# Cross-attention and expert layer on one core: the last step of a softmax sum moves to VectorE, score tile and maxima change places

## The chip, the cores and the metric

The kernel runs on one core of a Trainium2 chip. A core has TensorE (PE in the profile; PEld is its weight loading), VectorE (DVE), ScalarE (ACT), GpSimd (POOL) and the queue SyncE (SP) that issues transfers. The metric is the device time of one launch in microseconds (us); lower is better.

## The reference

Two batches of 512 tokens with 128 features attend, in 16 heads of 64, to 154 context rows and to themselves (666 keys, taken in six tiles of 128, of which the first two overlap). The result, through `Wo`, is added to the tokens, and a routed layer of 16 experts (four chosen per token) plus one shared expert follows. Cut to the part that the change touches:

```python
sim = jnp.einsum('bhqd,bhfd->bhqf', q, k)
sim = sim - jax.lax.stop_gradient(jnp.max(sim, axis=-1, keepdims=True))
sim = jnp.where(kv_mask, sim, -jnp.inf)
alphas = jax.nn.softmax(sim, axis=-1)
out = jnp.einsum('bhqf,bhfd->bhqd', alphas, v)
out = out.transpose(0, 2, 1, 3).reshape(b, q_len, INNER)
return out @ Wo
```

## The kernel before

The attention is cut into 16 units: a unit is one pair of heads of one batch, all 512 queries and six key tiles (`KT = 6`). Units are numbered 0 to 15 and use two sets of buffers in turn (`par`). Each engine has its own instruction stream, written out by hand, and semaphores are the only link between the streams; every engine runs strictly in the order of its stream.

In one turn of the loop TensorE works on three units at once. In the order of its stream, with the lines of the profile:

- `project_k`, `project_v`, `project_q` (L928 to L930, L946): keys and queries of unit u+1, values of unit u.
- `project_out` (L1018) of unit u-2, and `max_rows` (L967), which transposes the row maxima of unit u. It waits for `joined`, which VectorE's `join` (L658) gives.
- `weigh_values` (L989) of unit u-1: six steps j of probabilities times values. Steps 0 to 4 come first, then `denominators` (L999), which needs the finished sum `SUM` of the probabilities, then step 5.
- `score_tiles`: six score tiles of unit u (L979, two PSUM buffers in turn, so that tile n waits for the exponential of tile n-2), and between them eight `max_scores` products (L953) of unit u+1, numbered 0 to 7, also in two buffers in turn, so that product n waits until VectorE has reduced product n-2 (`next_max`). Product 1 writes where the last unit's weighted values lie and so waits for `on_done`.

ScalarE makes the six exponentials (L419) into `PR`. GpSimd adds the six tiles of `PR` in five steps of 128x1024 elements (L348, then L353 four times) into `SUM`, and ahead of them the low part `wq_lo` of a weight (L333). VectorE makes low parts of keys and queries (`KL`, `QL`), adds the projected output (`add_out`), inverts the denominators (`invert`, L629 to L633), scales the values (`norm_out`, L640), reduces the eight products (`maxima`, L649) and joins them (L658).

The last unit has its own code. There VectorE also takes statistics of the tokens of batch 0 (`token_stats`), waits for ScalarE's square root, and normalises them (`token_norm`, L698); TensorE transposes them back (`turn_back`, L866) behind the value products of unit 14, and goes on with the score tiles of unit 15. The routing of the experts hangs on this chain. The `expert_weights_low` products of GpSimd (L359) and `inputs_low` (L339) prepare low parts that are needed later.

Of the kernel before, what the change touches and what calls it, by code (L numbers as in the profile page):

```python
# [10 lines left out]
ALU = mybir.AluOpType  # L11
# [36 lines left out]
def build(nc, ctx, xt, xT, cx, mask, maskT, lngb, wqkv, wo, gate_w, gate_b, w1, w3, w2, ws2, ident, sel, own, out):  # L48
# [241 lines left out]
    @block.gpsimd  # L290
    def _(pool):
        nc.gpsimd.memset(eps[:, :], EPS).then_inc(pre_pool, 1)
        nc.gpsimd.memset(c_tok[0:RW, :, 1, :], 0.0).then_inc(pre_pool, 1)
        nc.gpsimd.memset(mcol_u8[:, :, :], 0).then_inc(pre_pool, 1)

        nc.gpsimd.memset(low4[:, :, :], 1.0).then_inc(pre_pool, 1)

        nc.gpsimd.memset(again[:, :, :], 1.0).then_inc(pre_pool, 1)
        nc.gpsimd.memset(nmw[:, :, :, :], 0.0).then_inc(pre_pool, 1)
        nc.gpsimd.memset(KR[:, :].bitcast(F32), 0.0).then_inc(pre_pool, 1)  # L300
        pool.wait_ge(pre_pool, PREP_POOL)
        nc.gpsimd.memset(ones[:, :], 1.0).then_inc(pre_pool, 1)
        nc.gpsimd.memset(again[:, :, 0:1], 0.0).then_inc(pre_pool, 1)
        nc.gpsimd.affine_select(out=low4[:, :, :], in_=low4[:, :, :], compare_op=ALU.is_gt, fill=0.0, base=0,
                                pattern=[[1, GROUPS], [-1, GROUPS]], channel_multiplier=0).then_inc(pre_pool, 1)

        pool.wait_ge(pre_pool, PREP_POOL + 3)
        for h in range(2):
            nc.gpsimd.memset(KR[DH * h:DH * h + 1, :].bitcast(F32), 1.0).then_inc(pre_pool, 1)

        pool.wait_ge(pre_pool, POOL_DONE)

        pool.wait_ge(ld_m, 16)
        nc.gpsimd.tensor_copy(valid[:, :, RW:], mrow_u8[:, :, 0:P]).then_inc(mask_ready, 1)
        nc.gpsimd.tensor_copy(valid[:, :, 0:REM], mrow_u8[:, :, P:]).then_inc(mask_ready, 1)
        nc.gpsimd.memset(valid[:, :, REM:RW], 0.0).then_inc(mask_ready, 1)

        pool.wait_ge(mask_ready, 3)
        nc.gpsimd.tensor_scalar(lat0[:, :, :], valid[:, :, :], -1.0, 1.0, ALU.mult, ALU.add).then_inc(mask_ready, 1)
        pool.wait_ge(ld_mT, 16 * 2)  # L320
        nc.gpsimd.tensor_scalar(kbias[:, :, :], mcol_u8[:, :, :], -1.0, BIG, ALU.add, ALU.mult).then_inc(bias_ready, 1)

        def latents_normed(level):

            pool.wait_ge(rsd_ready, level + 1)
            for src, rows, k in lat[1]:
                nc.gpsimd.tensor_scalar(src, src, mv[0:rows, 1, k, 0:1], sd[0:rows, 1, k:k + 1],
                                        ALU.subtract, ALU.mult).then_inc(pool_normed, 1)

        def weights_low(u):  # L330

            pool.wait_ge(wq_high, u)
            nc.gpsimd.tensor_tensor(wq_lo[:, :, :], wqk[:, :, :], wq_hi[:, :, :].bitcast(F32), ALU.subtract)\  # L333
                .then_inc(wq_low, 1)

        def inputs_low(b):

            pool.wait_ge(kv_high, b + 1)
            nc.gpsimd.tensor_tensor(kv_lo[:, b, :], kvT[:, b, :], kv_hi[:, b, :].bitcast(F32), ALU.subtract)\  # L339
                .then_inc(kv_low, 1)  # L340

        def sums(u, par, split=True, tiles=KT):
            s, pr = SUM[par], PR[par]
            if split:
                weights_low(u + 2)

            pool.wait_ge(exp_done, u * STU + 2)
            nc.gpsimd.tensor_tensor(s[:, :, :], pr[:, 0], pr[:, 1], ALU.add).then_inc(sum_step if tiles > 2 else sum_done, 1)  # L348
            for t in range(2, tiles):

                pool.wait_ge(exp_done, u * STU + t + 1)
                pool.wait_ge(sum_step, u * (KT - 2) + t - 1)
                nc.gpsimd.tensor_tensor(s[:, :, :], s[:, :, :], pr[:, t], ALU.add)\  # L353
                    .then_inc(sum_step if t < tiles - 1 else sum_done, 1)

        def expert_weights_low(k, w):

            pool.wait_ge(w13_high, k + 1)
            nc.gpsimd.tensor_tensor(w13_lo[:, k, :], w[:, :], w13_hi[:, k, :].bitcast(F32), ALU.subtract)\  # L359
                .then_inc(w13_low, 1)  # L360

        latents_normed(0)
        inputs_low(0)
        weights_low(1)
        latents_normed(1)
        sums(0, 0)
        expert_weights_low(0, w1s)
        sums(1, 1)
        expert_weights_low(1, w3s)
        inputs_low(1)  # L370
        with pool.Fori(1, PAIRS - 1) as i:
            sums(2 * i, 0)
            sums(2 * i + 1, 1)
        sums(UNITS - 2, 0, split=False)

        pool.wait_ge(comb_done, 1)
        sums(UNITS - 1, 1, split=False, tiles=LAST_SUMS)


    @block.scalar  # L380
# [158 lines left out]
    def _(dve):  # L539
# [86 lines left out]
        def invert(u):  # L626
# [6 lines left out]
            nc.vector.transpose(rden[:, :].rearrange("p (j a) -> p j a", a=32),  # L633
                                dinv[:, :].unsqueeze(2).broadcast_to([P, S // 32, 32])).then_inc(rden_done, 1)

        def norm_out(u):

            dve.wait_ge(rden_done, u + 1)
            dve.wait_ge(pv_done, u + 1)
            nc.vector.tensor_tensor(on[:, :], value_bank(u), rden[:, :], ALU.mult).then_inc(on_done, 1)  # L640
# [24 lines left out]
        def unit(u, par, pb=None, prev=True):  # L665
            other = 1 - par
            k_low(u + 1, other)
            q_low(u + 1, other)
            if pb is not None:
                add_out(u - 2, pb)  # L670
            elif prev:

                dve.wait_ge(pre_pe, 4)
                dve.wait_ge(kv_ready, 3)
                context_turned(1, right[0][:, 0:RW + P])
            if prev:
                invert(u - 1)
                norm_out(u - 1)
            else:

                dve.wait_ge(pre_pe, 3)
                latents_turned(1, left[1])
            maxima(u + 1, range(2 * QT))
            join(u + 1)
# [134 lines left out]
        token_stats(0)  # L819
        add_out(UNITS - 3, 1)  # L820
        token_norm(0)
        invert(UNITS - 2)
        norm_out(UNITS - 2)
        tokens_low(0)
# [32 lines left out]
    def _(pe):  # L857
# [99 lines left out]
        def next_max(u, par, ns):  # L957
            for n in ns:

                pe.wait_ge(max_done, u * 2 * QT + n - 1)  # L960
                max_scores(u, par, n)
# [55 lines left out]
            pe.wait_ge(on_done, u + 1)  # L1017
            nc.tensor.matmul(out_bank(u), wop[:, :], on[:, :], start=True, stop=True).then_inc(wo_done, 1)  # L1018

        FIRST_J, LAST_J = range(KT - 1), range(KT - 1, KT)  # L1020

        def unit(u, par, nb, vb, prev_out=True):
            other = 1 - par
# [23 lines left out]
        def score_tiles(u, par, prev=True, prev_out=True):  # L1047
# [6 lines left out]
            elif prev:  # L1054

                pe.wait_ge(kv_ready, 4)
            max_scores(u + 1, other, 0)

            pe.wait_ge(k_lo, u + 2)
            pe.wait_ge(rows_out, u + 1)  # L1060
            score_tile(u, par, 0)

            pe.wait_ge(v_out, u + 1)
            score_tile(u, par, 1)
# [3 lines left out]
            else:  # L1068

                pe.wait_ge(kv_ready, 3)  # L1070
            max_scores(u + 1, other, 1)
            score_tile(u, par, 2)
            next_max(u + 1, other, (2, 3))
            score_tile(u, par, 3)
            next_max(u + 1, other, (4,))
            score_tile(u, par, 4)
# [176 lines left out]
```

## Time and profile before

| What | Value |
|---|---|
| Median of 3 runs | 376.23 us (376.23 to 376.58) |
| The profiled execution's own time | 377.92 us |
| Its span (first to last instruction) | 376.2 us |
| TensorE busy | 351.3 us, 93% |
| VectorE busy | 257.5 us, 68% |
| ScalarE busy | 177.5 us, 47% |
| GpSimd busy | 214.0 us, 57% |
| Mean granted TensorE clock | 0.995 of full speed |

The profiled execution lies 1.7 us above its span; the timed runs have no profiler in them. Matmuls overlap, so a busy TensorE is not one without pauses: pauses are read from the distance between the starts of instructions.

### The profile page before, as it was taken

Reading aid. Unit: us, or ns where it says so; the run is one execution under the profiler, and the core shown is the slowest. Engines: PE = TensorE matmul, PEld = TensorE weight load, DVE = VectorE, ACT = ScalarE, POOL = GpSimd, SP = SyncE. Lnnn points to the kernel's source line nnn. Section 1 sums busy time; section 2 is a strip of 40 time slices with the busy share of each in tenths; the row PEclk is TensorE's granted clock in tenths of the full one; section 3 lists DMA queues with packets and bytes.
Section 4 is the critical chain, followed back from the end, with each engine's and each line's share of the span. In section 5 each row is a group of like instructions: output and inputs, shape, how many; then the busy total and the mean of one; then the engine's idle time right before and its main releaser. Section 6 shows DMA issues by size and latency. Waiting matters only on the chain.

```text
span 376.2 us, 5741 instructions
## 1 busy us (share of the span) xinstructions
PE 351.3 (93%) x2105; PEld 212.9 (57%) x2105; DVE 257.5 (68%) x440; ACT 177.5 (47%) x224; POOL 214.0 (57%) x126
## 2 busy tenths in 40 slices
PE   0689999999999999999999999999999999799995
PEld 0367574747474747474747465656565554366551
DVE  5877885848484848484849494857576763578564
ACT  2247573727272727272737273636354654047320
POOL 3355979876676758584949494949493906100000
PEclk9999999999999999999999999999999999899999
DMA  6510000000000000000000000000000001500061
GB/s 174 174 34 16 7 16 14 17 28 2 28 2 28 2 28 5 24 9 21 9 21 12 19 16 14 16 14 14 2 14 2 7 2 50 186 2 0 32 205 49
DMA packets 13696, 12.32 MB, mean 33 GB/s; under 512 B 2260, under 2 KB 10952, under 8 KB 13672
## 3 DMA queue, kind: packets, MB, share of 16 engines
q1 hardware_dynamic: 13384, 11.92, 10.3%
q8 instruction: 17, 0.28, 0.3%
q10 hardware_dynamic: 288, 0.07, 0.1%
q14 instruction: 7, 0.06, 0.0%
HBM read 11.39 MB, written 0.59 MB: 32 GB/s over the span
## 4 chain that ended last, share of the span: by engine, by line
PE 82%; DVE 6%; ACT 5%; SPq 2%; DMA 2%; issue 1%; DVEq 0%
PE psS L979 21%; PE psX L989 21%; PE psX L953 6%; PE psS L946 6%; ACT PR L419 5%; PE psX L999 4%; PE psX L1018 3%; PE psS L923 3%; SPq L282 2%; PE psS L928 2%; PE psX L967 2%; DVE nm L649 2%; PE psX L910 1%; PE psS L989 1%; PE psX L912 1%
## 5 line engine op out<-in xcount | busy, mean ns | idle before, releaser
L353 POOL TENSOR_TENSOR SUM<-SUM,PR 128x1024 f32<-128x1024 f32 x62 | 147.2, 2374 | 5.8
L649 DVE TENSOR_REDUCE nm<-psX 128x2 f32<-128x672 f32 x128 | 104.6, 853 | 17.0 <-PE psX L953 15.8
L348 POOL TENSOR_TENSOR SUM<-PR 128x1024 f32<-128x1024 f32 x16 | 38.4, 2399 | 83.4 <-ACT PR L419 71.2
L989 PE MATMUL psX<-PR,V 128*64 128x512 f32 x360 | 83.2, 596 | 0.0
L419 ACT ACTIVATE PR<-psS,kbias 128x1024 f32<-128x1024 f32 x32 | 33.9, 1113 | 93.0 <-PE psS L979 92.9
L419 ACT ACTIVATE PR<-psS 128x1024 f32<-128x1024 f32 x64 | 65.5, 1027 | 12.5 <-PE psS L979 11.5
L629 DVE STREAM_TRANSPOSE dturn<-psX 128x512 f32<-128x512 f32 x15 | 10.8, 717 | 62.8 <-PE psX L999 62.8
L989 PEld LDWEIGHTS psX<-PR,V 128*64 128x64 f32 x360 | 24.6, 137 | 45.2 <-issue 45.2
L953 PE MATMUL psX<-KH,QH 64*128 64x336 f32 x256 | 41.5, 358 | 2.3 <-ACT KH L408 0.9
L979 PE MATMUL psS<-QH,KH 64*128 64x512 f32 x192 | 40.1, 413 | 2.2 <-ACT PR L419 0.2
L953 PEld LDWEIGHTS psX<-KH,QH 64*128 64x128 f32 x256 | 24.2, 186 | 27.0 <-issue 13.7
L979 PE MATMUL psS<-QR,KR 64*128 64x512 f32 x192 | 38.2, 391 | 0.0
L979 PE MATMUL psS<-QH,KL 64*128 64x512 f32 x192 | 38.1, 390 | 0.0
L979 PE MATMUL psS<-QL,KH 64*128 64x512 f32 x192 | 38.0, 390 | 0.0
L658 DVE TENSOR_TENSOR nmw<-nm 128x8 f32<-128x8 f32 x16 | 27.3, 1707 | 0.6
L522 ACT ACTIVATE sil<-psX 128x512 f32<-128x512 f32 (+1 forms) x18 | 10.7, 597 | 31.7 <-PE psX L912 31.7
L946 PE MATMUL psS<-wv,kvT 128*128 128x128 f32 x192 | 25.4, 285 | 0.0
L946 PEld LDWEIGHTS psS<-wv,kvT 128*128 128x128 f32 x192 | 24.6, 200 | 0.8 <-issue 0.8
L979 PEld LDWEIGHTS psS<-QH,KH 64*128 64x128 f32 x192 | 18.2, 184 | 10.5 <-ACT PR L419 8.1
L910 PE MATMUL psX<-x_hi,w_hi 128*128 128x512 f32 (+1 forms) x36 | 19.0, 527 | 2.8 <-DVE psS L801 2.5
L979 PEld LDWEIGHTS psS<-QR,KR 64*128 64x128 f32 x192 | 18.3, 184 | 4.0
L979 PEld LDWEIGHTS psS<-QH,KL 64*128 64x128 f32 x192 | 18.2, 184 | 4.0
(183 smaller groups left out, 483.5 us busy)
## 6 DMA issues: line engine op xcount, KB each, us to landing
PR<-comb_rows SPq DMA_DIRECT2D x32, 128.0 KB, 2.9
wqk<-in_wqkv SPq DMA_DIRECT2D x16, 128.0 KB, 2.0
wv<-in_wqkv SPq DMA_DIRECT2D x16, 64.0 KB, 1.8
wop<-in_wo SPq DMA_DIRECT2D x16, 64.0 KB, 1.7
w1s<-in_w SPq DMA_DIRECT2D x1, 544.0 KB, 5.1
w3s<-in_w SPq DMA_DIRECT2D x1, 544.0 KB, 7.8
x_tok<-in_xt SPq DMA_DIRECT2D x2, 256.0 KB, 3.5
acc<-in_xT SPq DMA_DIRECT2D x1, 512.0 KB, 8.4
```

The lines of the kernel that those rows point to most:

```text
L348: nc.gpsimd.tensor_tensor(s[:, :, :], pr[:, 0], pr[:, 1], ALU.add).then_inc(sum_step if tiles > 2 else sum_done, 1)
L353: nc.gpsimd.tensor_tensor(s[:, :, :], s[:, :, :], pr[:, t], ALU.add)\
L419: nc.scalar.activation(PR[par][:, n, :, :].rearrange("p h s -> p (h s)"), psS[n % 2][:, :], ACT.Exp, scale=SCALE, **bias)\
L649: nc.vector.tensor_reduce(nm2[:, n // 2, n % 2, :], psX[n % 2][:, :].rearrange("p (h n) -> p h n", h=2)[:, :, 0:HALF], AX.X, ALU.max, nega ...
L658: nc.vector.tensor_tensor(nmw[:, :, :, 0], nm2[:, :, 0, :], nm2[:, :, 1, :], ALU.min).then_inc(joined, 1)
L910: nc.tensor.matmul(dst, w13_hi[:, k, cols], x2_hi[:, b, :], start=True, stop=False)
L923: nc.tensor.matmul(sum_bank(b), w2s[0:rows, c, :], h_tile(g)[0:rows, :], start=first, stop=last)\
L946: last = nc.tensor.matmul(psS[1][:, P * t:P * t + P], kvT[:, b, at:at + P], wv[:, :], start=True, stop=True)
L953: last = nc.tensor.matmul(psX[n % 2][:, 512 * h:512 * h + HALF], QH[par][r, P * t:P * t + P], KH[par][r, HALF * a:HALF * a + HALF], start= ...
L979: last = nc.tensor.matmul(psS[n % 2][:, 512 * h:512 * h + S], k[r, :], q[r, :], start=j == 0, stop=j == len(parts) - 1)
L989: last = nc.tensor.matmul(value_bank(u)[cols, :], V[par][:, j, cols], PR[par][:, j, h, :], start=j == 0, stop=j == KT - 1)
L999: last = nc.tensor.matmul(den_bank(u)[DH * h:DH * h + DH, :], ones[:, :], SUM[par][:, h, :], start=True, stop=True)
```

## The change

GpSimd now adds five of the six probability tiles (four steps), and VectorE adds the sixth (`last_sum`, a new function), placed after `add_out` in the loop and after `token_norm` in the last unit. GpSimd's `wq_lo` now waits for VectorE's step (`next_weights_low`), and three low parts at the start wait for `on_done`. On TensorE `denominators` stands after three value steps instead of five, score tile 0 stands ahead of maximum product 0, and product 2 ahead of score tile 2. The last unit keeps its GpSimd sums of four tiles.

```diff
+        def next_weights_low(u):
+
+            pool.wait_ge(sum_done, u + 1)
+            weights_low(u + 3)
...
         sums(0, 0)
+        next_weights_low(0)
+        pool.wait_ge(on_done, 1)
         expert_weights_low(0, w1s)
...
+        def last_sum(u, par):
+
+            dve.wait_ge(exp_done, u * STU + STU)
+            dve.wait_ge(sum_step, (u + 1) * (KT - 2))
+            nc.vector.tensor_tensor(SUM[par][:, :, :], SUM[par][:, :, :], PR[par][:, KT - 1], ALU.add).then_inc(sum_done, 1)
...
                 add_out(u - 2, pb)
-            elif prev:
+            if prev:
+                last_sum(u - 1, other)
+            if prev and pb is None:
...
         token_norm(0)
+        last_sum(UNITS - 2, 0)
         invert(UNITS - 2)
...
-        FIRST_J, LAST_J = range(KT - 1), range(KT - 1, KT)
+        FIRST_J, LAST_J = range(KT // 2), range(KT // 2, KT)
...
-            max_scores(u + 1, other, 0)
-
             pe.wait_ge(k_lo, u + 2)
             pe.wait_ge(rows_out, u + 1)
             score_tile(u, par, 0)
+            max_scores(u + 1, other, 0)
...
             max_scores(u + 1, other, 1)
+            next_max(u + 1, other, (2,))
             score_tile(u, par, 2)
-            next_max(u + 1, other, (2, 3))
+            next_max(u + 1, other, (3,))
```

On TensorE, in a unit of the loop, from the transposed maxima (`nmw`) over the value steps (`PR,V`, two instructions a step) and the denominators (`SUM,ones`) to the third score tile, before:

```order
L967 MATMUL psX<-idf,nmw 128x128 x4
L989 MATMUL psX<-PR,V 64x512 x10
L999 MATMUL psX<-SUM,ones 64x512 x2
L989 MATMUL psX<-PR,V 64x512 x2
L953 MATMUL psX<-KH,QH 128x336 x2
L979 MATMUL psS<-QH,KH 128x512 x2
L979 MATMUL psS<-QL,KH 128x512 x2
L979 MATMUL psS<-QH,KL 128x512 x2
L979 MATMUL psS<-QR,KR 128x512 x2
```

and with the change, where the same lines have moved by 27:

```order
L994 MATMUL psX<-idf,nmw 128x128 x4
L1016 MATMUL psX<-PR,V 64x512 x6
L1026 MATMUL psX<-SUM,ones 64x512 x2
L1016 MATMUL psX<-PR,V 64x512 x6
L1006 MATMUL psS<-QH,KH 128x512 x2
L1006 MATMUL psS<-QL,KH 128x512 x2
L1006 MATMUL psS<-QH,KL 128x512 x2
L1006 MATMUL psS<-QR,KR 128x512 x2
L980 MATMUL psX<-KH,QH 128x336 x2
```

The denominators stand two value steps earlier, and the maximum product (`KH,QH` into `psX`) has gone behind the first score tile.

On VectorE, in a unit of the loop of the change, from the low parts of keys and queries to the scaled values:

```order
L641 TENSOR_TENSOR KL<-psS,KH 128x672
L635 TENSOR_TENSOR QL<-psX,QH 128x512
L687 TENSOR_TENSOR acc<-acc,psX 128x512
L658 TENSOR_TENSOR SUM<-SUM,PR 128x1024
L647 STREAM_TRANSPOSE dturn<-psX 128x512
L649 RECIPROCAL dinv<-dturn 128x16
L651 STREAM_TRANSPOSE rden<-dinv 128x512
L664 TENSOR_TENSOR on<-psX,rden 128x512
```

The fourth row is new; the others stood in this order before.

On VectorE in the last unit of the change, from the join of unit 15's maxima over the token statistics to the scaled values of unit 14:

```order
L682 TENSOR_TENSOR nmw<-nm 128x8
L572 BN_STATS stats<-psX 128x6 x4
L575 BN_AGGR mv<-stats 128x2 x4
L687 TENSOR_TENSOR acc<-acc,psX 128x512
L722 RECIPROCAL sd<-sd 128x4
L724 TENSOR_SCALAR x2n<-psX,mv,sd 128x128 x4
L658 TENSOR_TENSOR SUM<-SUM,PR 128x1024
L647 STREAM_TRANSPOSE dturn<-psX 128x512
```

Here the new sum stands behind the six instructions of the token statistics and the normalisation.

## Rows read from the trace of the kernel before

**Rows 1.** The page's busy time by engine: us, share of the span, instructions.

```profile
PE 351.3 (93%) x2105; PEld 212.9 (57%) x2105; DVE 257.5 (68%) x440; ACT 177.5 (47%) x224; POOL 214.0 (57%) x126
```

**Rows 2.** Waits: engine, tile, line, releaser, total us, times, longest us.

```profile
PEld psS L979 <- ACT PR L419: 8.1, 17, 0.6
```

**Rows 3.** Timeline of TensorE in a unit: start us, duration us, instruction.

```profile
157.37 0.42 PE L953 MATMUL psX<-KH,QH 64*128 64x336 f32 x2
...
159.94 0.51 PE L979 MATMUL psS<-QH,KH 64*128 64x512 f32 x2
...
160.97 0.48 PE L953 MATMUL psX<-KH,QH 64*128 64x336 f32 x4
...
169.51 4.51 PE L989 MATMUL psX<-PR,V 128*64 128x512 f32 x20
...
173.85 1.03 PE L999 MATMUL psX<-SUM,ones 128*64 128x512 f32 x4
...
174.71 1.03 PE L989 MATMUL psX<-PR,V 128*64 128x512 f32 x4
...
175.67 0.42 PE L953 MATMUL psX<-KH,QH 64*128 64x336 f32 x2
```

**Rows 4.** Timeline of ScalarE, GpSimd and VectorE in the same unit.

```profile
158.77 2.12 ACT L419 ACTIVATE PR<-psS,kbias 128x1024 f32<-128x1024 f32 x2 [6.54 <-PE psS L979]
...
160.97 2.40 POOL L348 TENSOR_TENSOR SUM<-PR 128x1024 f32<-128x1024 f32 x1 [5.39 <-ACT PR L419]
...
161.33 3.32 DVE L649 TENSOR_REDUCE nm<-psX 128x2 f32<-128x672 f32 x4 [0.62 <-PE psX L953]
...
163.45 9.72 POOL L353 TENSOR_TENSOR SUM<-SUM,PR 128x1024 f32<-128x1024 f32 x4
...
166.54 1.79 DVE L658 TENSOR_TENSOR nmw<-nm 128x8 f32<-128x8 f32 x1
```

**Rows 5.** Groups of instructions by form: VectorE's sums with both inputs in SBUF.

```profile
L813 DVE TENSOR_TENSOR SUM<-SUM,PR 128x512 f32<-128x512 f32 x4 | 2.7, 684 | 0.0
...
L756 DVE TENSOR_TENSOR more<-sm_,top 128x64 f32<-128x64 f32 x2 | 0.5, 226 | 0.1
```

**Rows 6.** Timeline: where units 0, 1 and 14 open, and engines in unit 0.

```profile
27.83 0.17 DVE L658 TENSOR_TENSOR nmw<-nm 128x8 f32<-128x8 f32 x1
...
29.45 0.42 PE L953 MATMUL psX<-KH,QH 64*128 64x336 f32 x2 [0.51 <-DVE QL L617]
...
33.15 2.40 POOL L348 TENSOR_TENSOR SUM<-PR 128x1024 f32<-128x1024 f32 x1 [2.44 <-ACT PR L419]
35.69 9.99 POOL L353 TENSOR_TENSOR SUM<-SUM,PR 128x1024 f32<-128x1024 f32 x4
...
47.68 0.42 PE L953 MATMUL psX<-KH,QH 64*128 64x336 f32 x2
...
285.42 0.42 PE L953 MATMUL psX<-KH,QH 64*128 64x336 f32 x2
```

**Rows 7.** Timeline of the last unit: TensorE, VectorE and ScalarE.

```profile
297.09 4.51 PE L989 MATMUL psX<-PR,V 128*64 128x512 f32 x20
...
299.90 1.37 DVE L698 TENSOR_SCALAR x2n<-psX,mv,sd 128x128 f32<-128x128 f32 x4
...
303.45 0.66 PE L866 MATMUL psX<-idf,x2n 128*128 128x128 f32 x4
304.04 0.50 PE L979 MATMUL psS<-QH,KH 64*128 64x512 f32 x2
...
305.28 2.12 ACT L419 ACTIVATE PR<-psS,kbias 128x1024 f32<-128x1024 f32 x2
```

**Rows 8.** TensorE's longest late pause; busy time by stretch (PE, PEld, DVE, ACT, POOL, granted clock).

```profile
326.55 0.76 PE L910 MATMUL psX<-x_hi,w_hi 128*128 128x512 f32 x1 [2.54 <-DVE psS L801]
...
322.90:326.30 3.40, 1.12 (x6) 0.14 (x2) 2.17 (x4) 0.00 (x0) 0.00 (x0) 1.00 0.61 202
326.40:329.70 3.30, 3.15 (x7) 2.12 (x8) 2.89 (x6) 0.21 (x1) 0.00 (x0) 0.50 0.44 130
```

More of the change, by code:

```diff
@@ L340, in inputs_low, with sums @@
                 .then_inc(kv_low, 1)
-        def sums(u, par, split=True, tiles=KT):
+        def sums(u, par, tiles=KT - 1, whole=False):
             s, pr = SUM[par], PR[par]
-            if split:
-                weights_low(u + 2)
             pool.wait_ge(exp_done, u * STU + 2)
-            nc.gpsimd.tensor_tensor(s[:, :, :], pr[:, 0], pr[:, 1], ALU.add).then_inc(sum_step if tiles > 2 else sum_done, 1)
+            nc.gpsimd.tensor_tensor(s[:, :, :], pr[:, 0], pr[:, 1], ALU.add)\
+                .then_inc(sum_done if whole and tiles == 2 else sum_step, 1)
             for t in range(2, tiles):
@@ L353, in sums @@
                 nc.gpsimd.tensor_tensor(s[:, :, :], s[:, :, :], pr[:, t], ALU.add)\
-                    .then_inc(sum_step if t < tiles - 1 else sum_done, 1)
+                    .then_inc(sum_done if whole and t == tiles - 1 else sum_step, 1)
+        def next_weights_low(u):
+            pool.wait_ge(sum_done, u + 1)
+            weights_low(u + 3)
         def expert_weights_low(k, w):
@@ L365, in _ @@
         latents_normed(1)
+        weights_low(2)
         sums(0, 0)
+        next_weights_low(0)
+        pool.wait_ge(on_done, 1)
         expert_weights_low(0, w1s)
         sums(1, 1)
+        next_weights_low(1)
+        pool.wait_ge(on_done, 2)
         expert_weights_low(1, w3s)
+        sums(2, 0)
+        next_weights_low(2)
+        pool.wait_ge(on_done, 3)
         inputs_low(1)
-        with pool.Fori(1, PAIRS - 1) as i:
+        sums(3, 1)
+        next_weights_low(3)
+        with pool.Fori(2, PAIRS - 2) as i:
             sums(2 * i, 0)
+            next_weights_low(2 * i)
             sums(2 * i + 1, 1)
-        sums(UNITS - 2, 0, split=False)
+            next_weights_low(2 * i + 1)
+        sums(UNITS - 4, 0)
+        next_weights_low(UNITS - 4)
+        sums(UNITS - 3, 1)
+        sums(UNITS - 2, 0)
         pool.wait_ge(comb_done, 1)
-        sums(UNITS - 1, 1, split=False, tiles=LAST_SUMS)
+        sums(UNITS - 1, 1, tiles=LAST_SUMS, whole=True)
     @block.scalar
```

## The prediction

> **What bounds the kernel now.** I read the page first: TensorE is busy 93% of the span [rows 1], so a gain has to come out of TensorE's pauses or out of a chain that makes it wait. Then the list of waits: in 17 cases the weight load of a score tile stands idle for ScalarE's exponential, 8.1 us together or 0.48 each [rows 2]. That is idle time of weight loading, and only a part of it reaches the matmuls.
>
> Then the timeline of one unit. A unit opens with its first maximum product, at 157.37 and again at 175.67, and the third score tile starts 2.57 us after the opening, late by the exponential [rows 3]. Between units 1 and 14 lie 285.42 - 47.68 = 237.74 us [rows 6], 13 turns of 18.29. GpSimd starts its first sum at 160.97 and ends its last at 163.45 + 9.72 = 173.17; the denominators start at 173.85 [rows 3, 4]. So GpSimd's five sums were done 0.7 us before TensorE came for them: they did not bind, but there was little room.
>
> In the last unit the order is another: VectorE normalises the tokens until 299.90 + 1.37 = 301.27 and TensorE turns them back at 303.45, behind the value steps that began at 297.09 [rows 7].
>
> **The change, part by part.**
>
> *VectorE's step.* The trace has no sum of 128x1024 on VectorE. The nearest rows are 684 ns for 512 columns and 226 ns for 64, both with two inputs in SBUF [rows 5]: 1.02 ns a column, so 0.684 + 512 x 0.00102 = 1.21 us. The bounds: twice the 512-column row, 1.37, and that row with 512 columns at no more than half the slope, 0.95. I take 1.21, since the two rows lie on one line with the form in question. There is one danger: with GpSimd idle, VectorE's small join takes 0.17 us [rows 6], with GpSimd summing it takes 1.79 and ends at 168.33, where GpSimd's step ends (160.97 + 2.48 + 2 x 2.43 = 168.31) [rows 4]. A sum of VectorE that met a running GpSimd step would wait up to 2.4 us. Here GpSimd's next instruction (`wq_lo`) waits for this very sum, and in the last unit GpSimd waits for the routing, so I charge nothing for it.
>
> *The chain through GpSimd and VectorE, per unit.* It runs from a unit's opening to the next one's, and with the denominators two steps earlier it has less room. Where a score tile stands first, its exponential starts 305.28 - 304.04 = 1.24 us later, as the last unit shows [rows 7]; two exponentials take 2.12; GpSimd starts 160.97 - 160.89 = 0.08 behind them; four sums take 163.45 - 160.97 = 2.48 and three quarters of 9.72, 7.29, so 9.77 [rows 4]. Then two handovers, GpSimd to VectorE and VectorE to TensorE, 0.1 each, near that 0.08; the sum, 1.21; the denominators, 174.71 - 173.85 = 0.86; two value steps of (173.85 - 169.51)/5 = 0.87 and the last one with the passage to the next unit, 175.67 - 174.71 = 0.96 [rows 3]. Together 1.24 + 2.12 + 0.08 + 9.77 + 0.20 + 1.21 + 0.86 + 2.70 = 18.18 us.
>
> *TensorE's own pace.* With product 0 behind tile 0 and product 2 ahead of tile 2, more work stands in front of the third tile, so the wait for the exponential shrinks; at most 0.48 per unit goes [rows 2]. But product 2 needs the reduction of product 0, which now comes later. The product follows tile 0, about 1.0 us behind the opening, about as long as the tile at 159.94 has until the product at 160.97; a reduction starts 161.33 - 160.97 = 0.36 behind its product and takes 3.32/4 = 0.83 [rows 3, 4]; product 2 follows at about 2.3 and tile 2 cannot start before about 2.4, against 2.57. I take 0.2 of the 0.48, which makes 18.09. The chain above, 18.18, is the longer: TensorE reaches the denominators about 0.1 too early and waits there. The turn falls by 18.29 - 18.18 = 0.11, and 13 turns give **1.4 us**. The inversion also starts earlier; that has no price of its own, because the scaled values wait for the last value step in any case.
>
> *The first units.* From unit 0 to unit 1 there were 47.68 - 29.45 = 18.23 us. GpSimd began at 33.15 and its steps are slower there: 2.54 and three quarters of 9.99 [rows 6]. With a start 0.1 earlier (the first tile waits for the copied row maxima, so the exchange gives less there), 33.05 + 10.03 + 0.20 + 1.21 + 0.86 + 2.70 = 48.05: **0.4 us lost**. The low parts of the expert weights, now behind `on_done`, run before GpSimd's next sum: I count nothing, since unit 1's exponentials end about 3.4 us after its opening, the scaled values about 0.8 after it, and such a part of 1088 columns takes about 2.5 by the 2.40 for 1024 [rows 4]. Without that cover the first sum would slip by what is over.
>
> *The last unit.* Here VectorE's sum stands behind `token_norm`, which waits for a square root of ScalarE. Measured from the opening of unit 14, the normalisation ended at 301.27 - 285.42 = 15.85 [rows 6, 7]; I take 15.65, since the maxima end some 0.2 earlier. The sum takes 1.21 and the handover 0.1: the denominators cannot start before 16.96. TensorE began the value steps at 297.09 - 285.42 = 11.67, so 11.47 now, and three steps end at 14.1: it stands idle for some 2.8 us. Then 0.86 + 2.70: the tokens turn back at 20.52 instead of 303.45 - 285.42 = 18.03. That is **2.5 us lost**, and behind it, in TensorE's own stream, stand the score tiles, the routing and the expert layer, so nothing hides it.
>
> *The clock.* Behind TensorE's longest late pause, 2.54 us, the granted clock was 0.50 for the stretch from 326.40 to 329.70, after 1.00 before it [rows 8]: 1.2 instead of 2.4 GHz. The new pause of 2.8 us is as long, and dense matmuls follow it. Half of 3.3 us is 1.65; some of the low stretch may lie inside the pause, so I take **1.4 us**; the bounds are 0 and 1.65. The Trainium skill, "TensorE: Matmul & The Clock Gate", section "HAM oscillation — how this bites in real kernels", warns of idle gaps longer than this one; by it the clock would stay up and the time would be that of the second case below, but this trace shows a fall behind 2.54 us, and I go by the trace.
>
> **The sum.** -1.4 + 0.4 + 2.5 + 1.4 = +2.9 us. Against the profiled execution's own 377.92 (1.7 of it around its span) that makes 380.8 under the profiler; the median of the timed runs is 376.23, so I forecast 379.1, slower by 0.8%. Differences below 0.2%, 0.75 us, can hardly be told from none.
>
> **The rivals.**
> - *The pause in the last unit, but no fall of the clock*: -1.4 + 0.4 + 2.5 = +1.5, 377.7. For it: the only pause with a fall is one case, and the new one may be cut differently. Against it: it is longer.
> - *TensorE's own pace decides in the loop*: if VectorE's sum takes 0.95 or the handovers nothing, the chain drops under 18.09, and TensorE could lose up to the full 0.48. At 18.03 the 13 turns give 3.4 us; with 0.3 lost at the start, 2.5 at the end and no fall of the clock that is -0.6, 375.6, just about no change; with a turn of 18.0 it is faster. Against it: the two rows that price the sum agree.
> - *The other sign: the pause in the last unit is swallowed later.* TensorE stands idle for 2.54 us ahead of the expert layer, waiting for VectorE [rows 8]. If what VectorE does there hung on something that the new pause does not delay, the 2.5 us would come back there, with its clock stretch: 376.23 - 1.4 + 0.4 = 375.2, faster. It decides from the point where more than 1.8 us of the 2.5 is absorbed. Against it: VectorE's inversion there waits for TensorE's own last denominators.
> - *VectorE's sum is dearer*: at 1.37 or with longer handovers the turn is 18.34 or more; 0.05 x 13 = 0.7 lost instead of 1.4 won gives 381.2 with the clock.
>
> **How the numbers follow.** Forecast 0.43 (its own range 378.0 to 380.2); no fall of the clock 0.21; TensorE's pace 0.15; the pause swallowed 0.13; a dearer sum 0.08. The range is 375.4 to 380.3: it leaves out the far ends of the third and fourth case and most of the last. Slower: nearly all of the first (0.43), most of the second (0.15) and the last (0.08), 0.66 less a little for errors that all share, so 0.63. Faster: the fourth with 0.12 and 0.06 of the third, 0.18. Within 0.2%: the rest, 0.19.
>
> **What would show it.** In the loop: turns of 18.18, the denominators beginning right behind a VectorE sum of 1.21 us, the third score tile without its wait. At the start of unit 1: 48.05. In the last unit: an idle TensorE of some 2.8 us ahead of the denominators, with VectorE's sum as the releaser, and a granted clock of 0.5 behind it. The forecast is wrong if the sum of unit 14 comes before TensorE does, if the turn falls under 18.0 or stays at 18.29, or if the clock holds.

## The result, and the profile after the change

The changed kernel takes 382.39 us (median of 4 runs, 380.83 to 383.81) against 376.40 for the kernel before on the same chip (4 runs, 376.23 to 377.40): a ratio of 1.0153, interval 1.0108 to 1.0197. Six runs on another chip, beside 11 of the kernel before, gave 382.07 against 376.97, 1.0146 [1.0113, 1.0179]. It is slower, as forecast, but by twice the forecast's 0.8%, and the time lies above the range, which ended at 380.3. The ratios here and below leave out runs more than 1.5% above the fastest of their kernel, one of experiment 1 (384.6) and one of experiment 2 (380.98).

Three parts of the profile's page of the changed kernel: busy time by engine, the chain of work that ended last, by engine, and two groups of instructions (busy us, mean ns of one, idle us ahead and its releaser).

```profile
PE 354.1 (93%) x2105; PEld 213.9 (56%) x2105; DVE 278.4 (73%) x455; ACT 178.7 (47%) x224; POOL 179.2 (47%) x111
...
PE 71%; POOL 14%; DVE 8%; ACT 4%; issue 2%; DMA 1%; POOLq 0%; DVEq 0%
...
L658 DVE TENSOR_TENSOR SUM<-SUM,PR 128x1024 f32<-128x1024 f32 x15 | 18.4, 1225 | 8.1 <-POOL SUM L351 8.1
...
L333 POOL TENSOR_TENSOR wq_lo<-wqk,wq_hi 128x256 fp32r<-128x256 f32 x15 | 10.9, 728 | 23.2 <-DVE SUM L658 18.1
```

Against [rows 1] GpSimd lost 34.8 us of work (214.0 to 179.2) and VectorE gained 20.9, and TensorE's share stands at 93% as before. The share of GpSimd in the chain that ended last, 14%, is the thing to notice. In the kernel before the same row of the page has no GpSimd in it:

```profile
PE 82%; DVE 6%; ACT 5%; SPq 2%; DMA 2%; issue 1%; DVEq 0%
```

GpSimd does a sum less in each unit, and is nevertheless on the path now.

One unit in the middle, in the timelines of its four engines (start, duration, instruction; the unit opens with its first score tile, at 158.69 and again at 176.98). It answers to [rows 3, 4].

```profile
158.69 0.50 PE L1006 MATMUL psS<-QH,KH 64*128 64x512 f32 x2
...
159.72 0.32 PE L980 MATMUL psX<-KH,QH 64*128 64x336 f32 x2
...
159.93 2.20 ACT L437 ACTIVATE PR<-psS,kbias 128x1024 f32<-128x1024 f32 x2 [6.62 <-PE psS L1006]
...
160.57 0.40 PE L1006 MATMUL psS<-QR,KR 64*128 64x512 f32 x2
...
162.21 2.40 POOL L345 TENSOR_TENSOR SUM<-PR 128x1024 f32<-128x1024 f32 x1 [6.36 <-ACT PR L437]
...
164.69 7.30 POOL L351 TENSOR_TENSOR SUM<-SUM,PR 128x1024 f32<-128x1024 f32 x3
...
170.58 2.79 PE L1016 MATMUL psX<-PR,V 128*64 128x512 f32 x12
...
172.02 1.22 DVE L658 TENSOR_TENSOR SUM<-SUM,PR 128x1024 f32<-128x1024 f32 x1 [0.50 <-POOL SUM L351]
173.39 1.08 PE L1026 MATMUL psX<-SUM,ones 128*64 128x512 f32 x4
174.27 2.77 PE L1016 MATMUL psX<-PR,V 128*64 128x512 f32 x12
176.98 0.50 PE L1006 MATMUL psS<-QH,KH 64*128 64x512 f32 x2
```

The turn is 176.98 - 158.69 = 18.29, what it was before. The three value steps start at 170.58, which is 11.89 after the opening and 0.25 earlier than before (169.51 - 157.37 = 12.14 in [rows 3]); TensorE gained that. It gives it back at the denominators: VectorE's sum ends at 173.24 and they start 0.15 later, while three value steps of 0.87 [rows 3] end at about 173.19. TensorE has waited some 0.2 us there.

The last unit, TensorE and VectorE:

```profile
298.69 2.79 PE L1016 MATMUL psX<-PR,V 128*64 128x512 f32 x12
...
301.34 1.36 DVE L724 TENSOR_SCALAR x2n<-psX,mv,sd 128x128 f32<-128x128 f32 x4
...
302.62 1.21 DVE L658 TENSOR_TENSOR SUM<-SUM,PR 128x1024 f32<-128x1024 f32 x1
...
303.98 1.21 PE L1026 MATMUL psX<-SUM,ones 128*64 128x512 f32 x4 [2.50 <-DVE SUM L658]
...
304.91 4.42 PE L1016 MATMUL psX<-PR,V 128*64 128x512 f32 x12
```

This answers to [rows 7]: the normalisation, the sum behind it, a TensorE that stands idle for 2.50 us, and value steps that then run slowly (4.42 us for the three, against 2.79). The busy times by stretch (PE, PEld, DVE, ACT, POOL, then the granted clock) show why:

```profile
301.50:304.00 2.50, 0.02 (x2) 0.05 (x2) 2.33 (x5) 1.09 (x2) 0.00 (x0) 1.00 0.00 0
304.05:304.75 0.70, 0.70 (x4) 0.30 (x6) 0.00 (x0) 0.00 (x0) 0.00 (x0) 1.00 0.00 0
304.85:308.20 3.35, 3.35 (x10) 1.21 (x8) 1.68 (x3) 0.00 (x0) 0.00 (x0) 0.50 0.02 5
```

The granted clock went to 0.50, the lower of its two levels, some 0.8 us after TensorE had begun to work again.

**Where the time went.** I cut each profiled execution at the same five places: the opening of units 0, 1 and 14, and the place in the last unit where the tokens are turned back (`x2n` into `psX`). The pieces add up to the span. All kernels of the study are in the table, since the experiments below are read from it; "changed again" is the same changed kernel, profiled a second time.

| kernel | to unit 0 | 0 to 1 | 1 to 14 | 14 to turning back | rest | span |
|---|---|---|---|---|---|---|
| before | 29.45 | 18.24 | 237.74 | 18.03 | 72.73 | 376.2 |
| changed | 29.54 | 18.54 | 239.00 | 22.19 | 72.72 | 382.0 |
| changed again | 29.59 | 18.56 | 238.92 | 20.52 | 72.55 | 380.1 |
| last sum ahead of the normalisation | 29.45 | 18.54 | 238.97 | 18.50 | 73.16 | 378.6 |
| four value steps first | 29.59 | 17.78 | 234.78 | 19.64 | 75.01 | 376.8 |
| both of these | 27.82 | 17.78 | 234.65 | 17.79 | 72.57 | 370.6 |
| before + tile order | 29.74 | 18.07 | 237.96 | 17.97 | 72.61 | 376.4 |
| half a sum | 29.94 | 18.03 | 234.92 | 21.69 | 72.59 | 377.2 |
| GpSimd's waits exchanged | 28.33 | 18.36 | 237.62 | 21.95 | 72.60 | 378.9 |
| low parts as before | 29.42 | 20.73 | 245.73 | 20.54 | 72.76 | 389.2 |
| both, old tile order | 27.84 | 18.00 | 237.77 | 17.83 | 72.71 | 374.2 |
| both, waits exchanged | 28.44 | 17.69 | 234.67 | 17.65 | 72.87 | 371.3 |

From before to changed the span grows by 5.8 us: 0.1 ahead of unit 0, 0.3 from unit 0 to 1, 1.3 from unit 1 to 14, 4.2 in the last unit, nothing behind it. The prediction had 0, +0.4, **-1.4**, +2.5 with +1.4 of clock, 0. The loop's term has the wrong sign and accounts for 2.7 of the 2.9 us between forecast and profile; the clock's was there in one execution and not in the other.

Within the 13 turns, the eight from unit 4 on take 18.28 on average (18.29 before). The five others take 18.46, 18.83, 18.47 (units 1 to 3), 18.47 and 18.55 (units 12 and 13), together 1.34 more than five turns of before. These are units whose GpSimd program is written out, outside the hardware loop: units 2, 3, 12 and 13 by the change, unit 1 already before it, where its turn was 18.28.

### The profile page after: what moved, and what is told of

Same layout as the page of the kernel before. It is cut to its first block, busy times and chain, and to the rows that moved or that the text cites. A ratio compares the mean times of both kernels' runs of the same rounds, so it can differ in the third digit from the quotient of the medians.

```text
span 382.0 us, 5733 instructions
## 1 busy us (share of the span) xinstructions
PE 354.1 (93%) x2105; PEld 213.9 (56%) x2105; DVE 278.4 (73%) x455; ACT 178.7 (47%) x224; POOL 179.2 (47%) x111
## 4 chain that ended last, share of the span: by engine, by line
PE 71%; POOL 14%; DVE 8%; ACT 4%; issue 2%; DMA 1%; POOLq 0%; DVEq 0%
PE psS L1006 19%; PE psX L1016 17%; POOL SUM L351 9%; PE psX L1026 4%; PE psX L980 4%; PE psS L973 4%; PE psS L950 3%; POOL SUM L345 3%; PE psX L1045 3%; PE psX L937 2%; PE psX L939 2%; PE psX L938 2%; DVE SUM L658 2%; ACT PR L437 2%; PE psS L1016 1%
## 5 line engine op out<-in xcount | busy, mean ns | idle before, releaser
L351 POOL TENSOR_TENSOR SUM<-SUM,PR 128x1024 f32<-128x1024 f32 x47 | 111.8, 2378 | 5.5 <-POOL SUM L351 0.5
L1016 PE MATMUL psX<-PR,V 128*64 128x512 f32 x360 | 85.2, 606 | 0.0
L437 ACT ACTIVATE PR<-psS,kbias 128x1024 f32<-128x1024 f32 x32 | 35.1, 1117 | 95.8 <-PE psS L1006 95.7
L1016 PEld LDWEIGHTS psX<-PR,V 128*64 128x64 f32 x360 | 27.6, 139 | 43.9 <-issue 43.9
L1006 PE MATMUL psS<-QH,KH 64*128 64x512 f32 x192 | 41.4, 427 | 1.0 <-ACT QR L443 0.8
L682 DVE TENSOR_TENSOR nmw<-nm 128x8 f32<-128x8 f32 x16 | 30.2, 1886 | 0.6
L658 DVE TENSOR_TENSOR SUM<-SUM,PR 128x1024 f32<-128x1024 f32 x15 | 18.4, 1225 | 8.1 <-POOL SUM L351 8.1
L973 PE MATMUL psS<-wv,kvT 128*128 128x128 f32 x192 | 24.1, 275 | 0.0
L973 PEld LDWEIGHTS psS<-wv,kvT 128*128 128x128 f32 x192 | 23.4, 191 | 0.7 <-issue 0.7
L333 POOL TENSOR_TENSOR wq_lo<-wqk,wq_hi 128x256 fp32r<-128x256 f32 x15 | 10.9, 728 | 23.2 <-DVE SUM L658 18.1
```

The source lines that it names most:

```text
L437: nc.scalar.activation(PR[par][:, n, :, :].rearrange("p h s -> p (h s)"), psS[n % 2][:, :], ACT.Exp, scale=SCALE, **bias)\
L658: nc.vector.tensor_tensor(SUM[par][:, :, :], SUM[par][:, :, :], PR[par][:, KT - 1], ALU.add).then_inc(sum_done, 1)
L682: nc.vector.tensor_tensor(nmw[:, :, :, 0], nm2[:, :, 0, :], nm2[:, :, 1, :], ALU.min).then_inc(joined, 1)
L973: last = nc.tensor.matmul(psS[1][:, P * t:P * t + P], kvT[:, b, at:at + P], wv[:, :], start=True, stop=True)
L1006: last = nc.tensor.matmul(psS[n % 2][:, 512 * h:512 * h + S], k[r, :], q[r, :], start=j == 0, stop=j == len(parts) - 1)
L1016: last = nc.tensor.matmul(value_bank(u)[cols, :], V[par][:, j, cols], PR[par][:, j, h, :], start=j == 0, stop=j == KT - 1)
```

## The experiments

The theory when they began was that the chain through GpSimd and VectorE's sum binds in every unit and took the gain, and that the last unit costs the rest. The rival was that TensorE itself has not become faster, the exchange of tiles and products being worth nothing.

**1. The last unit's sum ahead of the normalisation.** It takes away the last unit's pause alone.

```diff
-        token_norm(0)
         last_sum(UNITS - 2, 0)
+        token_norm(0)
```

> The changed kernel, with VectorE's sum of unit 14 ahead of the token normalisation instead of behind it. Theory (a chain GpSimd's four steps, VectorE's sum, denominators sets every turn; in the last unit the sum's place makes a pause): the turn of the loop stays at 18.28 us, the denominators of unit 14 start 14.9 us behind the unit's opening instead of 16.9, the tokens turn back at 18.4 instead of 20.5, and TensorE's pause there falls from 2.5 to 0.7 us: 2.1 us less, and with no fall of the clock there about 3.2 us less, 379.2. Rival (the pause is swallowed later, and the loss lies in the loop alone): 382.4, unchanged. Rival (the later normalisation delays the turning back by its own 0.8 us): turn back at 19.2, 1.3 us less.

The profile, VectorE and TensorE in the last unit:

```profile
300.51 1.23 DVE L658 TENSOR_TENSOR SUM<-SUM,PR 128x1024 f32<-128x1024 f32 x1 [0.80 <-POOL SUM L351]
...
301.89 1.08 PE L1026 MATMUL psX<-SUM,ones 128*64 128x512 f32 x4 [0.51 <-DVE SUM L658]
...
305.47 0.66 PE L893 MATMUL psX<-idf,x2n 128*128 128x128 f32 x4
```

The pause is 0.51 instead of 2.50, and the tokens turn back 18.50 after the opening instead of 20.52: the place in VectorE's queue cost 2.0 us. The loop stays as it was, 238.97. The timed runs do not show the 2.0 well: 381.68 us (378.3 to 384.6, 6 runs), 1.0106 [1.0066, 1.0146], which overlaps the changed kernel's interval. They scatter more than 6 us, with mean granted clocks of 0.978 to 0.995; the profile, not the median, carries this verdict.

**2. Four value steps ahead of the denominators instead of three.** TensorE comes to the denominators 0.9 us later, so the chain has room.

```diff
-        FIRST_J, LAST_J = range(KT // 2), range(KT // 2, KT)
+        FIRST_J, LAST_J = range(4), range(4, KT)
```

> The changed kernel, with the denominators behind four value steps instead of three. Theory (TensorE comes to the denominators 0.24 us before the sum is there, in every unit): TensorE's own pace shows, a turn of 18.05 instead of 18.28 and no slower turns at the start, so 239.0 us from unit 1 to unit 14 become 234.7; in the last unit two steps instead of three stand behind the pause, 0.9 us less; together 5.2 us less, 377.2, or 376 without the fall of the clock. Rival (the exchange of score tile and maximum product made TensorE's own pace longer, or the reductions do): the turn stays at 18.28 and only the last unit gains, 381.5.

The turns of units 1 to 13 are 18.03 to 18.12, also in those outside the loop, and units 1 to 14 take 234.78, 4.2 us less than the changed kernel. So the chain theory holds and the rival falls: TensorE's own pace had become 18.05, and the wait at the denominators hid it. The time is 377.36, 1.0001 [0.9978, 1.0024], no change against before, since the last unit still loses (19.64) and the rest takes 75.01 instead of 72.73: behind the second pause the granted clock stayed at 0.50 for the whole stretch from 326.1 to 332.7 in this execution.

**3. Both.**

> The changed kernel with both edits: VectorE's sum of unit 14 ahead of the token normalisation, and the denominators behind four value steps. Theory: turns of 18.05, the denominators of unit 14 reached without a pause at about 15.1 us behind the opening, turn back at 17.8: against the kernel before 13 x 0.24 = 3.1 us from the loop and 0.3 from the last unit, 373.0. Rival (the loop is slowed by the exchange, not by the chain): 378.5. Rival (moving a sum to VectorE costs by itself, through its port shared with GpSimd): join and sum longer than in the changed kernel, over 376.

One unit of this kernel, on GpSimd, VectorE and TensorE:

```profile
159.93 7.28 POOL L351 TENSOR_TENSOR SUM<-SUM,PR 128x1024 f32<-128x1024 f32 x3
...
165.80 3.65 PE L1016 MATMUL psX<-PR,V 128*64 128x512 f32 x16
...
167.25 1.22 DVE L658 TENSOR_TENSOR SUM<-SUM,PR 128x1024 f32<-128x1024 f32 x1 [0.49 <-POOL SUM L351]
...
169.29 1.03 PE L1026 MATMUL psX<-SUM,ones 128*64 128x512 f32 x4
```

VectorE's sum ends at 168.47, 0.82 us before TensorE comes to the denominators, and nothing waits. The time is 374.32 us (372.44 to 376.66, 9 runs) against 377.47 for before on the same chip, 0.9924 [0.9898, 0.9949]: faster than both kernels.

**4. The exchange of tile and product alone,** on the kernel before.

```diff
-            max_scores(u + 1, other, 0)
             ...
             score_tile(u, par, 0)
+            max_scores(u + 1, other, 0)
```

(and the third pair of products, which stood behind the third tile, ahead of it, as in the change.)

> The kernel before with the order of score tiles and maximum products alone: score tile 0 ahead of product 0, product 2 ahead of score tile 2; GpSimd makes all five steps and the denominators stay behind five value steps. Theory: the third tile loses its wait, but VectorE's scaled values come late (the denominators are late), so product 2 waits 0.2 us for the reduction of product 0: a turn of about 18.15, 1.8 us less than before, 374.5; bounds 18.05 (373.2) and 18.28 (376.3). Rival (the exchange itself costs): a turn over 18.3 and more than 376.6.

376.54, 0.9996 [0.9977, 1.0014], turns of 18.29 to 18.33: nothing, where I had expected 18.15. The reason stands on VectorE. First this kernel, then the one of experiment 3, which has the same order of tiles and gains:

```profile
157.64 0.51 PE L979 MATMUL psS<-QH,KH 64*128 64x512 f32 x2
...
158.68 0.69 DVE L640 TENSOR_TENSOR on<-psX,rden 128x512 f32<-128x512 f32 x1
159.29 3.30 DVE L649 TENSOR_REDUCE nm<-psX 128x2 f32<-128x672 f32 x4
...
160.45 0.39 PE L979 MATMUL psS<-QH,KH 64*128 64x512 f32 x2
```

```profile
153.94 0.50 PE L1006 MATMUL psS<-QH,KH 64*128 64x512 f32 x2
...
154.12 0.69 DVE L664 TENSOR_TENSOR on<-psX,rden 128x512 f32<-128x512 f32 x1
155.33 0.86 DVE L673 TENSOR_REDUCE nm<-psX 128x2 f32<-128x672 f32 x1 [0.52 <-PE psX L980]
...
156.50 0.39 PE L1006 MATMUL psS<-QH,KH 64*128 64x512 f32 x2
```

The third tile starts at 160.45 and at 156.50. With the denominators only one value step ahead of the end, the inversion reaches into the next unit and the scaled values (`on`) start 1.04 us after its opening. The first reduction of the maxima stands behind them in VectorE's queue and starts 1.65 after the opening, without a pause; the third score tile, which has a product that needs this reduction in front of it, starts at 2.81. With earlier denominators `on` starts 0.18 after the opening, the reduction at 1.39, waiting for TensorE, and the third tile at 2.56. The 0.25 us between the two is the whole gain per turn.

**5. Half a sum.** VectorE adds the sixth tile for half of the queries only; the denominators of the others lack it.

```diff
-  SUM[par][:, :, :], SUM[par][:, :, :], PR[par][:, KT - 1]
+  SUM[par][:, :, 0:S // 2], SUM[par][:, :, 0:S // 2], PR[par][:, KT - 1, :, 0:S // 2]
```

> The changed kernel with VectorE's sum cut to half of the queries (the sixth tile is left out of the denominators of the other half). Theory (GpSimd's four steps, VectorE's sum and what follows the denominators set the turn): the sum takes 0.7 instead of 1.23 us, the chain falls under TensorE's own pace, the turn goes from 18.28 to 18.05 and no lower, and the slower turns at both ends of the loop go as well: 239.0 us from unit 1 to unit 14 become 234.7, in all about 5 us less than the changed kernel, 377.4. Rival (the denominators' place or the exchange sets the turn, not the sum): 18.28, unchanged, 382.

The sum's row in the groups of instructions:

```profile
L658 DVE TENSOR_TENSOR SUM<-SUM,PR 128x512 f32<-128x512 f32 x15 | 10.4, 691 | 8.2 <-POOL SUM L351 8.2
```

0.69 instead of 1.22, so the chain is 0.53 shorter, 17.76 by the measured terms, and the turns fall to 18.03 to 18.10, TensorE's own pace, in all units but one: unit 2, where GpSimd stands still for 0.50 us between two sums (experiment 6 shows the same place), has 18.28. With the denominators still behind three value steps this shows the chain theory by itself: the length of the chain, and not the place of the denominators, decided. The time is 376.13, 0.9985 [0.995, 1.002]: 2.8 us won in the units, 3.7 lost in the last one.

**6. GpSimd's two waits exchanged,** in the units written out.

```diff
             for t in range(2, tiles):
+                if isinstance(u, int):
+                    pool.wait_ge(sum_step, u * (KT - 2) + t - 1)
                 pool.wait_ge(exp_done, u * STU + t + 1)
-                pool.wait_ge(sum_step, u * (KT - 2) + t - 1)
+                if not isinstance(u, int):
+                    pool.wait_ge(sum_step, u * (KT - 2) + t - 1)
```

> The changed kernel; in the GpSimd steps that stand outside its loop the wait for the step before is written ahead of the wait for the exponential instead of behind it. Theory (outside the loop each step of GpSimd starts 0.15 us behind the last one instead of 0.08, because the wait for the step before is an instruction of its own; the change moved four more units out of the loop, and since the chain binds, each of them costs 0.2): the turns of units 1, 3, 12 and 13 go from 18.47 to 18.28, that of unit 2 from 18.83 to 18.6, 1.0 us less in all. Rival (those turns are long because of code loading or of the low parts that stand between): unchanged.

GpSimd in units 2 and 3 of the changed kernel, and then the same of this one:

```profile
70.06 2.40 POOL L345 TENSOR_TENSOR SUM<-PR 128x1024 f32<-128x1024 f32 x1
72.60 4.90 POOL L351 TENSOR_TENSOR SUM<-SUM,PR 128x1024 f32<-128x1024 f32 x2
78.00 2.37 POOL L351 TENSOR_TENSOR SUM<-SUM,PR 128x1024 f32<-128x1024 f32 x1 [0.50 <-POOL SUM L351]
...
88.88 2.39 POOL L345 TENSOR_TENSOR SUM<-PR 128x1024 f32<-128x1024 f32 x1 [0.92 <-ACT PR L437]
91.42 7.42 POOL L351 TENSOR_TENSOR SUM<-SUM,PR 128x1024 f32<-128x1024 f32 x3
```

```profile
70.97 7.31 POOL L354 TENSOR_TENSOR SUM<-SUM,PR 128x1024 f32<-128x1024 f32 x3
...
86.77 2.40 POOL L345 TENSOR_TENSOR SUM<-PR 128x1024 f32<-128x1024 f32 x1 [0.92 <-ACT PR L440]
89.25 7.30 POOL L354 TENSOR_TENSOR SUM<-SUM,PR 128x1024 f32<-128x1024 f32 x3
```

A sum waits for two things, the exponentials and its own predecessor. In the written-out units of the changed kernel the trace has a semaphore instruction of its own for the second wait, between two sums, at each step, and the next sum starts 2.54 after the last (91.42 - 88.88); four of them take 9.96. In the loop, and here, it is 2.48 and 9.78. Where the chain binds, that is 0.18 a unit: the turns of units 1, 2, 3, 12 and 13 are 18.27 to 18.32 now, and units 1 to 14 take 237.62 instead of 239.00. The gap of 0.50 us in unit 2 has gone as well; what made it so long in that one place stays open. The time is 380.68, 1.0085 [1.0052, 1.0118].

**7. The low parts where they were,** ahead of GpSimd's sums, so that they no longer wait for VectorE's step: the change without its third part.

```diff
         sums(0, 0)
-        next_weights_low(0)
-        pool.wait_ge(on_done, 1)
         expert_weights_low(0, w1s)
+        weights_low(3)
         ...
+            weights_low(2 * i + 2)
             sums(2 * i, 0)
-            next_weights_low(2 * i)
```

> The changed kernel with GpSimd's low parts where they were: ahead of each unit's first sum, with no wait for VectorE's sum and none for the scaled values. Theory (a VectorE sum with both inputs in SBUF and a GpSimd instruction that reads SBUF cannot run together): the 0.73 us part runs right behind GpSimd's fourth step, VectorE's sum starts or lasts 0.7 us longer, and since the chain binds the turn grows from 18.28 to 19.0: 9 us more, 391. Rival (VectorE's sum goes first and the low part waits): the turn stays at 18.28 and the third part of the change is worth nothing, 382.

One unit, GpSimd, VectorE and TensorE:

```profile
178.05 0.73 POOL L333 TENSOR_TENSOR wq_lo<-wqk,wq_hi 128x256 fp32r<-128x256 f32 x1
...
178.12 1.74 DVE L647 TENSOR_TENSOR SUM<-SUM,PR 128x1024 f32<-128x1024 f32 x1 [0.51 <-POOL SUM L351]
...
180.01 1.08 PE L1015 MATMUL psX<-SUM,ones 128*64 128x512 f32 x4 [0.52 <-DVE SUM L647]
```

GpSimd starts its low part 0.07 us before VectorE's sum, and the sum takes 1.74 instead of 1.22: 0.51 more, and not the whole 0.73 that I had expected. The wait at the denominators grows by as much, and the turn is 18.79. In units 0 and 1 the expert's low part of 2.5 us runs beside the sum, which then takes 3.42 and 3.49, with turns of 20.7. In all three cases the sum ends 1.08 to 1.09 us after GpSimd's instruction has ended. In all 389.68, 1.0321 [1.0247, 1.0396]; the third part of the change is worth 7 us. By the Trainium skill ("SBUF — State Buffer", section "Who interferes with whom") a VectorE instruction with two inputs in SBUF contends with a GpSimd instruction that reads SBUF, and the trace agrees: two inputs in SBUF, and 1.22 becomes 1.74 or 3.4 with the length of what runs beside it.

**8. The kernel of experiment 3 with the old order of tile and product.**

> The kernel with four value steps ahead of the denominators and VectorE's sum of unit 14 ahead of the normalisation (the fastest so far), with score tiles and maximum products in the order of the kernel before. Theory (the exchange pays only where the scaled values come early, since otherwise product 2 waits for VectorE): here they come early, so the old order gives the third tile its wait back: a turn of 18.2 to 18.3 instead of 18.05, about 2.5 us more than with the exchange, 376.5. Rival (the exchange is worth nothing here either, and the early denominators alone brought the gain): 18.05, 374.3.

376.74, 1.0004 [0.9965, 1.0044], turns of 18.28 to 18.31. With experiment 4 this shows that neither half gives anything by itself: early denominators without the exchange 18.29, the exchange without early denominators 18.30, both 18.05.

**9. The kernel of experiment 3 with GpSimd's waits of experiment 6.**

> The fastest version so far (denominators behind four value steps, VectorE's sum of unit 14 ahead of the normalisation) with GpSimd's two waits swapped outside its loop as well. Theory (with four value steps the sum is there 0.7 us before TensorE comes, so GpSimd no longer binds): GpSimd's last step of units 1 to 3, 12 and 13 ends 0.2 us earlier, but the turns stay at 18.05 and the time with them, 374.3 or 0.992 of the kernel before. Rival (GpSimd still binds somewhere at the ends of the loop): up to 1 us less.

374.07, 0.9924 [0.9899, 0.9948], turns of 18.03 to 18.11, units 1 to 14 in 234.67: the same as in experiment 3. Where the chain has 0.82 us to spare, 0.18 of it costs nothing.

**10. The changed kernel again.**

> The changed kernel once more, beside the version above and on the same chip. Theory (4.2 us lie in the loop and the last unit, and the clock adds or takes 1.6 us for each fall of an execution): 1.0 to 1.5% over the kernel before; executions with equal numbers of falls differ from those of the kernel before by 4 to 5 us. Rival (the loss is mainly the clock's): no difference between executions of both kernels with the full clock.

382.07, 1.0146. Its profile differs from the first one in the last unit, and there alone by more than 0.2 us:

```profile
304.00 1.08 PE L1026 MATMUL psX<-SUM,ones 128*64 128x512 f32 x4 [2.55 <-DVE SUM L658]
...
307.58 0.66 PE L893 MATMUL psX<-idf,x2n 128*128 128x128 f32 x4
```

```profile
304.05:307.50 3.45, 3.45 (x16) 1.18 (x16) 1.68 (x3) 0.00 (x0) 0.00 (x0) 1.00 0.03 5
```

The same pause, 2.55 us, and no fall of the clock. From the denominators to the turning back it takes 3.58, with the fall 5.28: the fall costs 1.70 where it happens.

## Why the prediction missed

**What bounds the kernel: right.** TensorE stays at 93%, and the chain with little room in [rows 3, 4] is the one that came to bind.

**VectorE's step: right.** 1.21 forecast from [rows 5], 1.225 measured. Charging nothing for GpSimd beside it was right too, and rests on the third part alone: experiment 7 puts a price of 0.51 a unit on it.

**The loop: this is the step that failed.** "The turn falls by 18.29 - 18.18 = 0.11, and 13 turns give 1.4 us." It lost 1.3 us instead, 2.7 off, in two parts of the same size.
- The chain is 18.29 and not 18.18. Term by term, forecast and measured: first exponential 1.24, 1.24; two exponentials 2.12, 2.20; GpSimd's start 0.08, 0.08; four sums 9.77, 9.78; handovers 0.20, 0.03 + 0.15; the sum 1.21, 1.22; denominators 0.86, 0.88; three value steps and the passage 2.70, 2.71. Most of it is the second exponential: product 0 now stands between the first two score tiles, the second tile ends at 160.57 + 0.40 = 160.97, and its exponential starts at 161.01, 1.08 behind the first. Before, where one tile followed the other, the two started 1.01 apart (158.77 and 159.78), and from there I had taken the 2.12. An error of 0.6% in the chain is the whole gain, for what was left was a difference of two numbers of 18 us. That should have made the loop's term a range around nothing.
- Five of the 13 turns run on GpSimd's written-out program, with 0.18 us a unit more between the sums and 0.50 once. Before, that cost nothing, because GpSimd had 0.7 us to spare; I took one unit of the loop for all, although [rows 6] show the 2.54 in unit 0. Experiment 6 gives 1.4 us back (239.00 to 237.62).

**TensorE's own pace: right,** 18.09 forecast, 18.05 measured in experiments 2, 3, 5 and 9, but only where the chain leaves room and `on` is early. The reason I gave, a filled wait at the third tile, is what the rows of experiment 4 show: the third tile starts 2.56 after the opening, hardly earlier than the 2.57 of before, but product 2 now stands in front of it.

**The first units: right.** The turn of unit 0 takes 18.54, forecast 48.05 - 29.45 = 18.60. That unit 1 also opens at 48.07, forecast 48.05, is in part luck, as it hangs on the length of the start (46.69 in experiment 6). The expert's low parts are covered, with nothing to spare: in unit 2 such a part ends at 67.48 + 2.54 = 70.02, and GpSimd's first sum starts at 70.06, 3.52 after the opening, as in the units of the loop.

**The last unit: right.** Denominators 16.90 after the opening, forecast 16.96; the tokens turn back at 20.52 without a fall of the clock, forecast 20.52. The pause was 2.50 instead of 2.8, half of that because the value steps began 0.14 later than I took. Experiment 1 moves 2.0 of these 2.5 us away.

**The clock: its size about right, its evidence not.** It cost 1.70 in one profiled execution and nothing in the other. It does not carry the miss: five of the ten timed runs of the changed kernel have a mean granted clock of 1.000, and they take 380.75 to 382.18, above the range too. And the row I went by, the fall behind the pause of 2.54 us [rows 8], costs the kernel before next to nothing. The changed kernel, profiled again, has that pause without a fall:

```profile
330.69 0.47 PE L937 MATMUL psX<-x_hi,w_hi 128*128 128x512 f32 x1 [2.54 <-DVE psS L827]
...
333.57 1.10 PE L950 MATMUL psS<-hT,w2s 128*128 128x512 f32 x2 [1.25 <-DVE on L664]
```

At the full clock TensorE waits 1.25 us for `on` a little later; at half of it that wait is gone. The rest of the program behind the turning back takes 72.55 without that fall and 72.72 with it. The prediction weighed this row against the Trainium skill, "TensorE: Matmul & The Clock Gate", section "HAM oscillation — how this bites in real kernels", which warns of longer gaps: the pause of 2.55 without a fall agrees with it, the pause of 2.50 with one does not, and the measurement decides.

**The rivals.** In the last unit *no fall of the clock* and the forecast are both seen, one in each profiled execution; the loop that both assumed is seen in neither. *The pause is swallowed later* is refuted: the rest takes 72.72 and, before, 72.73. (Its turning point of 1.8 us does not follow from its own terms: -1.4 + 0.4 + 2.5 changes sign at 1.5 absorbed and is 0.75 faster at 2.25.) *TensorE's own pace decides* is refuted for this kernel, and is what experiment 2 makes. *VectorE's sum is dearer* came nearest in time, 381.2, by a wrong mechanism: its turn of 18.34 came close, the sum's price did not change.

## What to carry to other kernels

A chain that had 0.7 us to spare must be added up again, in the new order of every engine on it, before work is taken out of its slack; a gain that is the difference of two long chains is worth no more than the error of their longest term. Code that a hardware loop does not cover is another program: read a unit of each kind. And when an instruction moves to another engine, look at what stands ahead of it in that engine's queue in the last turn, where the order is usually a special one: here two lines exchanged there, and one value step more ahead of the denominators, turn 1.5% lost into 0.8% won.

## What the runs showed of the hardware

- The start of the program has two lengths: unit 0 opens at 27.8 to 28.4 us in four of the twelve profiled executions and at 29.4 to 29.9 in the eight others, and the two executions of the changed kernel began differently. It is TensorE's first work that differs; first the kernel before, then the kernel of experiment 3:

```profile
18.71 0.93 PE L953 MATMUL psX<-KH,QH 64*128 64x336 f32 x4 [0.91 <-ACT KH L408]
19.56 2.93 PE L946 MATMUL psS<-wv,kvT 128*128 128x128 f32 x12
```

```profile
18.10 0.57 PE L980 MATMUL psX<-KH,QH 64*128 64x336 f32 x4 [0.91 <-ACT KH L426]
18.60 1.60 PE L973 MATMUL psS<-wv,kvT 128*128 128x128 f32 x12
```

  The first execution of the changed kernel began like the second of these, and then a fall of the clock at 24.9 us came on top; its unit 0 opened at 29.54. The same matmuls take 2.93 and 1.60 us, nearly the ratio of the clock's two levels. The profile prints a granted clock of 1.00 for both, but the trace has no clock record that early: its first one grants the full level from 22.57 us on in the first execution and from 16.59 on in the second. In the seven executions in which these matmuls take 2.75 to 2.93 the first record lies at 21.96 to 23.03, in the five in which they take 1.60, the first of the changed kernel among them, at 16.59 to 18.09. So the start is long where the full clock comes late, and the printed 1.00 ahead of the first record is no reading. The 1.6 us fit the two groups in which the timed runs of the kernel before lie even at a mean granted clock of 1.000 (375.8 to 376.4 in 21 of 23, and 377.4 and 377.5), but the timed runs have no trace, so that link is argued and not shown. Each timed run also lies 1.7 to 1.8 us above its own span, so the profiled execution's 1.7 above its span is no cost of the profiler, as I had it. It means that up to 1.6 us of a single comparison here is the start and not the change.
- What decides whether the clock falls behind a pause stays open. The same 2.5 us in the same place had a fall in one execution and none in another, and in experiment 5 the clock fell after a pause of 2.00.
- In GpSimd's written-out program the order of two waits of one instruction is worth 0.06 us between dependent sums: 2.54 from start to start with the wait for the exponential first, 2.48 with the wait for the sum before it first.
